# First work items of an attention block: load order of batch 1, and which engine normalises and scales the keys

### What does this kernel compute?

```python
x = layer_norm(ctx, ln_m_g, ln_m_b)          # 512 context tokens of each batch
lat = layer_norm(_layernorm(x0), ln_l_g, ln_l_b)   # its 256 latents
q = lat @ Wq
k, v = split(concat([x, lat], axis=1) @ Wkv)       # 768 keys, 16 heads of 64
attn = softmax((q @ k.T) * 64 ** -0.5)
x0 = x0 + (attn @ v) @ Wout
# then: dense-computed top-2 MoE FFN, a second cross attention, a second MoE FFN
```

### What does the change do?

The load of x for batches 1 to 3 is split: batch 1's part goes first, then batch 1's context, then the rest. VectorE does gain and bias of the keys of batches 1 to 3 straight from PSUM, twice, once with a float16 result (the high part) and once with a float32 result (`keys_affine`), in place of ScalarE's step and VectorE's rounding. Batch 3 is normalised by VectorE (`normalise_keys` on VectorE) during item 2, and batch 2 by ScalarE behind item 0 and no longer ahead of it. ScalarE rounds the queries of item 0 between the latents and the tokens of batch 1, and VectorE puts the low part of item 0's queries between the two halves of batch 2's statistics.

```diff
--- before.py
+++ after.py
@@ -169,7 +169,7 @@
 
 
 
-        x_loaded = [sem("x_loaded_first"), sem("x_loaded_rest")]
+        x_loaded = [sem("x_loaded_first"), sem("x_loaded_second"), sem("x_loaded_rest")]
         w_first_loaded, w_rest_loaded, ln_loaded = sems("w_first_loaded w_rest_loaded ln_loaded")
         ctx_loaded = [sem(f"ctx_loaded{b}") for b in range(B)]
         small_loaded = sem("small_loaded")
@@ -293,8 +293,11 @@
                 load(sp, wout_sb[:, lo:hi, :], wout_v[:, lo:hi, :], s)
 
             pair_weights(0, 1, w_first_loaded)
-            load(sp, x_cur[:, QT:NT, :], A["x"].rearrange("b (j p) d -> p (b j) d", p=P)[:, QT:NT, :], x_loaded[1])
-            for b in range(1, B):
+            x_v = A["x"].rearrange("b (j p) d -> p (b j) d", p=P)
+            load(sp, x_cur[:, QT:2 * QT, :], x_v[:, QT:2 * QT, :], x_loaded[1])
+            load(sp, ctx_sb[:, 1, :, :], ctx_v[:, 1, :, :], ctx_loaded[1])
+            load(sp, x_cur[:, 2 * QT:NT, :], x_v[:, 2 * QT:NT, :], x_loaded[2])
+            for b in range(2, B):
                 load(sp, ctx_sb[:, b, :, :], ctx_v[:, b, :, :], ctx_loaded[b])
             sp.wait_ge(ctx_loaded[1], 16)
             pair_weights(1, NPAIR, w_rest_loaded)
@@ -437,6 +440,7 @@
             def keys_low(b, k):
                 lo, hi = KEY_PARTS[k]
                 pool.wait_ge(keysT_high_ready, 2 * b + k + 1)
+                pool.wait_ge(keysT_copied, 2 * b + k + 1)
                 pool.tensor_tensor(ktl[:, b, lo:hi], early[:, b * NK + lo:b * NK + hi], kth[:, b, lo:hi],
                                    ALU.subtract).then_inc(keysT_low_ready, 1)
 
@@ -600,11 +604,9 @@
             pair_T(0)
             keys_T(0, 1)
             pair_AB(0)
-            for k in range(2):
-                normalise_keys(1, k, 3)
+            normalise_keys(1, 0, 3)
             queries_high(0)
-            for k in range(2):
-                normalise_keys(2, k, 4)
+            normalise_keys(1, 1, 3)
             for n in range(ITEMS):
                 if LAG <= n < ITEMS - 1:
                     queries_high(n + 1)
@@ -614,21 +616,17 @@
                 probs_high(n, 0)
                 if n < LAG:
                     queries_high(n + 1)
-                if n < 2:
-                    keys_T(n + 1, 0)
-                    keys_T(n + 1, 1)
                 if n >= LAG and n in pairs_T:
                     pair_T(pairs_T[n])
-                if n in (3, 4):
-                    keys_T(B - 1, n - 3)
                 if n >= LAG:
                     attended_high(n - LAG)
                 exponentials(n, 1)
                 probs_high(n, 1)
+                if n == 0:
+                    for k in range(2):
+                        normalise_keys(2, k, 4)
                 if n == 2:
                     pair_T(pairs_T[n])
-                    for k in range(2):
-                        normalise_keys(B - 1, k, B + 1)
 
             def high_weights(e):
 
@@ -811,12 +809,12 @@
                 settle()
                 nc.vector.tensor_scalar(var_e[:, lo:hi], mv[:, lo:hi, 1], eps, None, ALU.add).then_inc(s, 1)
 
-            def key_stats(b, split=False):
+            def key_stats(b, split=False, parts=(0, 1)):
 
                 lat, tok = slice(b * KT + CT, (b + 1) * KT), slice(b * KT, b * KT + CT)
 
                 def latents():
-                    dve.wait_ge(x_loaded[min(b, 1)], 16)
+                    dve.wait_ge(x_loaded[min(b, 2)], 16)
                     for j in range(QT):
                         stats_of(x_cur[:, QT * b + j, :], b * KT + CT + j)
 
@@ -836,15 +834,18 @@
                     for i in range(part.start, part.stop):
                         step(nc.vector.bn_aggr(mv[:, i, :], stats[:, i, :]))
 
-                latents()
-                if split:
-                    settle()
-                    aggregate(lat)
-                    settle()
-                    minus_means(lat)
-                    settle()
-                    latents_variance().then_inc(key_var_ready, 1)
-                tokens()
+                if 0 in parts:
+                    latents()
+                    if split:
+                        settle()
+                        aggregate(lat)
+                        settle()
+                        minus_means(lat)
+                        settle()
+                        latents_variance().then_inc(key_var_ready, 1)
+                    tokens()
+                if 1 not in parts:
+                    return
                 settle()
                 part = tok if split else slice(tok.start, lat.stop)
                 aggregate(part)
@@ -864,6 +865,24 @@
                 if low:
                     dve.wait_ge(keysT_high_ready, 2 * b + k + 1)
                     nc.vector.tensor_tensor(ktl[:, b, lo:hi], src, kth[:, b, lo:hi], ALU.subtract).then_inc(keysT_low_ready, 1)
+
+            def keys_affine(b, k):
+
+                lo, hi = KEY_PARTS[k]
+                g = 2 - 2 * k
+                dve.wait_ge(keysT_made, 2 * b + k + 1)
+                for dst, s in ((kth[:, b, lo:hi], keysT_high_ready), (early[:, b * NK + lo:b * NK + hi], keysT_copied)):
+                    nc.vector.tensor_scalar(dst, KEYS_PS[b][k], ln_cols[:, g:g + 1], ln_cols[:, g + 1:g + 2],
+                                            ALU.mult, ALU.add).then_inc(s, 1)
+
+            def normalise_keys(b, k):
+
+                dve.wait_ge(key_shift_ready, B + 1)
+                for i in (range(CT, KT), range(CT))[k]:
+                    m = b * KT + i
+                    src = ctx_sb[:, b, i, :] if i < CT else x_cur[:, QT * b + i - CT, :]
+                    nc.vector.tensor_scalar(kvf[:, b, i, :], src, mv[:, m, 0:1], rstd[:, m:m + 1],
+                                            ALU.subtract, ALU.mult).then_inc(keys_normalised, 1)
 
             def pair_AB_low(p):
                 dve.wait_ge(pair_ab_high_ready, p + 1)
@@ -906,9 +925,11 @@
             keys_high(0, 0, low=True)
             keys_high(0, 1, low=True)
             pair_AB_low(0)
-            key_stats(2)
+            key_stats(2, parts=(0,))
             queries_low(0)
+            key_stats(2, parts=(1,))
             key_stats(B - 1)
+            dve.wait_ge(ln_loaded, 64)
             for n in range(ITEMS):
                 maximum(n, 0)
                 if LAG <= n < ITEMS - 1:
@@ -916,13 +937,17 @@
                 if n in pairs_AB:
                     pair_AB_low(pairs_AB[n])
                 maximum(n, 1)
+                if n == 2:
+                    normalise_keys(B - 1, 0)
                 if n < LAG:
                     queries_low(n + 1)
                 if n < 2:
-                    keys_high(n + 1, 0)
-                    keys_high(n + 1, 1)
+                    keys_affine(n + 1, 0)
+                    keys_affine(n + 1, 1)
+                if n == 2:
+                    normalise_keys(B - 1, 1)
                 if n in (3, 4):
-                    keys_high(B - 1, n - 3)
+                    keys_affine(B - 1, n - 3)
                 if n >= LAG:
                     attended_low(n - LAG)
                 if n > LAG:
```

### What did one profiled run look like?

One profiled execution on the slowest core, in us unless ns is written; L12 is line 12 of the kernel. 1 busy time (PEld: TensorE's weight loads), 2 busy tenths in 40 slices (PEclk: granted clock), 3 DMA queues, 4 the chain that ended last, 5 costly groups with the idle time before them and its releaser, 6 DMA issues.

```text
span 509.1 us, 11530 instructions
## 1 busy us (share of the span) xinstructions
PE 471.6 (93%) x4065; PEld 354.7 (70%) x4065; DVE 379.5 (75%) x980; ACT 395.3 (78%) x768; POOL 297.0 (58%) x244
## 2 busy tenths in 40 slices
PE   6568999999999999999999999998789888999993
PEld 5346777777777777777777777795567665767773
DVE  4857667776776776776776777768978789899987
ACT  4798898998998998998998899934645658787771
POOL 3586675787888787887788888832720002241102
PEclk9699999999999999999999999998999999999998
DMA  6579999999999999999799999992000003343211
GB/s 162 159 134 193 204 199 188 189 203 192 177 224 221 208 195 224 183 209 199 170 191 186 161 189 181 184 182 84 2 2 0 2 1 84 84 105 84 43 22 44
DMA packets 252793, 72.06 MB, mean 142 GB/s; under 512 B 234320, under 2 KB 251584, under 8 KB 252736
## 3 DMA queue, kind: packets, MB, share of 16 engines
q1 hardware_dynamic: 250832, 70.67, 70.2%
q10 hardware_dynamic: 1904, 0.66, 0.5%
HBM read 12.58 MB, written 0.52 MB: 26 GB/s over the span
## 4 chain that ended last, share of the span: by engine, by line
PE 65%; DVE 10%; ACT 3%; issue 3%; POOL 1%; DVEq 0%; ACTq 0%; POOLq 0%
PE ps L1304 19%; PE ps L1322 7%; PE ps L1324 7%; PE ps L1323 7%; PE ps L1575 2%; PE ps L1577 2%; PE ps L1576 2%; PE ps L1560 2%; PE ps L1562 2%; PE ps L1561 2%; PE ps L1232 2%; PE ps L1522 1%; PE ps L1342 1%; DVE mid L1145 1%; PE ps L1344 1%
## 5 line engine op out<-in xcount | busy, mean ns | idle before, releaser
L428 POOL TENSOR_TENSOR phl<-probs,phl 128x768 f16<-128x768 f32 x128 | 210.1, 1643 | 64.3 <-ACT phl L590 63.6
L882 DVE TENSOR_REDUCE neg_max<-ps 128x1 f32<-128x768 f32 x128 | 121.7, 951 | 42.9 <-PE ps L1304 42.8
L582 ACT ACTIVATE probs<-ps,neg_max 128x768 f32<-128x768 f32 x128 | 115.6, 903 | 7.4 <-DVE neg_max L882 2.4
L1304 PE MATMUL ps<-kv,qkh 128*128 128x512 f16 (+1 forms) x512 | 105.5, 329 | 7.3 <-ACT qkh L576 4.2
L590 ACT CAST phl<-probs 128x768 f16<-128x768 f32 x128 | 106.5, 832 | 3.8
L1322 PE MATMUL ps<-ptT,kv 128*128 128x256 f16 x384 | 104.7, 273 | 0.0
L1324 PE MATMUL ps<-ptT,kv 128*128 128x256 f16 x384 | 104.7, 273 | 0.0
L1323 PE MATMUL ps<-ptT,kv 128*128 128x256 f16 x384 | 104.7, 273 | 0.0
L1304 PEld LDWEIGHTS ps<-kv,qkh 128*128 128x128 f16 x512 | 46.8, 98 | 28.7 <-ACT qkh L576 7.3
L1304 PE MATMUL ps<-kv,qkl 128*128 128x512 f16 (+1 forms) x256 | 63.2, 329 | 0.0
L423 POOL TENSOR_TENSOR rstd<-var_e,minus_half 128x4 f32<-128x4 f32 (+2 forms) x14 | 14.5, 1034 | 76.0 <-DVE var_e L812 65.0
(11 more groups left out here) (199 smaller groups left out, 957.8 us busy)
## 6 DMA issues: line engine op xcount, KB each, us to landing
ptT<-phl SPq DMA_TRANSPOSE x128, 3.5
w_in_sb<-in_L_ffn_w_in SPq DMA_DIRECT2D x16, 128.0 KB, 2.8
mid<-in_L_ffn_w_out SPq DMA_DIRECT2D x16, 128.0 KB, 2.7
w1n<-in_L_ffn_w SPq DMA_DIRECT2D x6, 256.0 KB, 3.1
w2n<-in_L_ffn_w SPq DMA_DIRECT2D x6, 256.0 KB, 3.3
w<-in_L_xattn_Wkv SPq DMA_DIRECT2D x1, 896.0 KB, 5.9
ctx_sb<-in_ctx SPq DMA_DIRECT2D x3, 256.0 KB, 7.6
w1n<-in_L_ffn_w SPq DMA_DIRECT2D x4, 128.0 KB, 2.7
```

The costliest lines, as they stand in the source:

```text
L428: pool.tensor_tensor(lo, probs[:, j, :], hi, ALU.subtract).then_inc(probs_low_ready, 1)
L582: nc.scalar.activation(probs[:, j, :], S_PS[j][:, 0:NK], ACT.Exp, bias=neg_max[:, j:j + 1], accum_out=den[:, 2 * (n % 8) + j, :]).then_inc ...
L882: nc.vector.tensor_reduce(neg_max[:, j:j + 1], S_PS[j][:, 0:NK], op=ALU.max, axis=AX.X, negate=True).then_inc(max_ready, 1)
L1304: last = mm(S_PS[j][:, lo:hi], w[:, n % 2, q], keys[:, b, lo:hi], start=start, stop=w is qkl, skip_group_check=True)
```

### How long did it take before?

| | before |
|---|---|
| median of 3 runs | 513.48 us (511.82 to 514.76) |
| profiled execution | 510.9 us, span 509.1 us |
| PE busy | 471.6 us (93%) |
| ACT busy | 395.3 us (78%) |
| DVE busy | 379.5 us (75%) |
| POOL busy | 297.0 us (58%) |
| chain that ended last | PE 65%, DVE 10%, ACT 3% |

### What was predicted before the run?

TensorE was taken to bound the attention once full; closing its last gap at 45.2 instead of 45.88 gives 0.7 us, perhaps 0.3 us more between 48 and 60 us. Forecast 512.6 us, range 510.5 to 514.4 us.

### Did it help?

Run time went up by 0.64%.

The changed kernel takes 515.55 us (median of 20 runs, 513.27 to 518.74) against 512.09 us (20 runs, 510.78 to 514.87) for the kernel before. The ratio is 1.0064, 95% interval 1.0051 to 1.0077: slower by 3.3 us by that ratio (the two medians lie 3.5 us apart), where 512.6 us (510.5 to 514.4) had been predicted.

The account below looks back on a forecast made before the run.

Parts of the forecast that it names:

- perhaps 0.3 us more: TensorE between 48 and 60 us: perhaps 0.3 us of its 0.33 us idle time goes as well.
- The start: Batch 1's load and item 0's queries: scores start some 1.9 us earlier, about 0.8 us left at the first maximum.
- What items 1 and 2 give back: ScalarE's batch 2 (about 2.4 us) and VectorE's double PSUM reads (2.2 us a batch) put item 2's maxima about 0.8 us later.
- Item 3's scores forecast at 34.5: TensorE at item 3: scores start at about 34.5 in place of 33.80.
- a stretching of this work beside GpSimd: VectorE's batch 3 and affine passes stretch, delaying maxima of items 2 to 4 by 2 us: 515.5 us; slower by over 0.5%: 0.06.
- TensorE is full from there: TensorE from item 3's scores on: full, with item 4's scores starting some 0.2 us sooner.
- The last affine step: VectorE behind item 4's maximum, which comes 0.6 us earlier than 43.43: item 0's projection starts at about 45.2, not 45.88.

Follow-up runs that it names:

- the first four experiments: Changed kernel with batch 3 back on ScalarE (1.0033), batch 3 behind the low part (1.0039), affine step back (1.0063); kernel before with batch 3 on VectorE (1.0053).
- the six other kernels: Batch 3 back 1.0033, behind low part 1.0039, kernel before with it on VectorE 1.0053, affine step back 1.0063, batches 3 and 2 back 1.0022, TensorE gaps filled 1.0049.

### Why was the prediction wrong?

The forecast was a gain of 0.7 us, perhaps 0.3 us more, most likely within 0.5% of the kernel before; the kernel became 3.3 us slower. **The main cause that the runs show is batch 3's normalising on VectorE, put between item 2's maximum and the low part of item 3's queries.** In the changed kernel that low part could have started at 33.79 and started at 35.25, because two 128x128 tiles took 2.45 us while GpSimd subtracted; TensorE stood idle for 2.81 us ahead of item 3's scores, where it had been 2.02 us. Three runs show it. With batch 3 alone put back on ScalarE the kernel took 513.22 us and its ratio to the kernel before fell from 1.0064 to 1.0033. With the same VectorE work moved behind the low part it took 513.64 us and the ratio was 1.0039. With this part alone put into the kernel before, the ratio was 1.0053 (514.13 us). So it is worth about half of the loss by the run that takes it out, and more by the run that puts it in; each of these ratios is known to about 0.2%.

Point by point:

- **The start: right in kind.** It was forecast that the split load and the earlier rounding would bring item 0's scores 1.9 us forward and its first maximum 0.8 us. Measured: 17.35 to 15.84, 1.5 us, and 19.46 to 18.73, 0.7 us.
- **What items 1 and 2 give back: right in kind.** The delays of batch 2 on ScalarE and of the affine passes (gain and bias, now done twice on VectorE) were to take back most of the start. Item 2's maxima were forecast 0.8 us late and came 0.54 us late (30.67 for 30.13) and about 0.85 us late (32.00 for 31.15). The doubled affine passes took 2.4 us a batch for 2.2 forecast, with 0.80 us for 512 columns where 0.68 us of another operation had been taken.
- **Item 3's scores forecast at 34.5: the step that failed.** They came at 35.76. Batch 3's tiles on VectorE had no term in the sum, and no reason was given for that; in front of the low part they cost 1.46 us, and 0.54 us had been lost before them, near the 0.7 us forecast. The price was in the profile before: VectorE's roundings of the keys, of the same SBUF-to-SBUF kind, took 0.42 us for 512 columns at 12.87 us, with nothing on GpSimd but six columns of the power. But two roundings at 23.45 us, of 256 and 512 columns, took 1.43 us together while GpSimd's 1.64 us subtraction ran:

```profile
12.38 1.32 POOL L423 TENSOR_TENSOR rstd<-var_e,minus_half 128x6 f32<-128x6 f32 x1 [4.53 <-DVE var_e L856]
...
12.87 0.42 DVE L863 CAST kv<-early 128x512 f16<-128x512 f32 x1
...
22.75 1.64 POOL L428 TENSOR_TENSOR phl<-probs,phl 128x768 f16<-128x768 f32 x1 [1.65 <-ACT phl L590]
...
23.45 1.43 DVE L863 CAST kv<-early 128x256 f16<-128x256 f32 x2
```

  The prediction named a stretching of this work beside GpSimd as the way to a slower kernel, up to 515.5 us, but gave slower only 6%.
- **"TensorE is full from there": wrong.** TensorE was to have no more gaps behind item 3 and to start item 4's scores 0.2 us earlier. It waited 2.81 us for item 3, and worked the next stretch (36 to 42 us) at a granted clock of 0.72, part of it at 1.2 GHz, where before it had 2.4 GHz throughout. Item 4's scores came at 41.89 for 39.39, 2.5 us late.
- **The last affine step: right that its place decides, wrong in its time.** The last affine step of the keys stands behind a maximum of item 4, ahead of item 0's projection. That projection was to start at 45.2 and started at 48.33, because the maximum ahead of the affine step began at 45.79 and not at 42.8.

Where the 3.3 us lie: in the two profiled executions 2.45 us at item 0's projection, kept by a TensorE that is 59.8 of 60 us busy behind it. The rest is less certain. Executions of the change have a lower mean granted clock (0.977 against 0.981). In executions with about the same clock, 0.977 to 0.978, the median span was 513.4 us (12 executions) against 510.6 us (6 executions, taken beside the first four experiments), so about 2.8 us are left without it. In the profiled execution a further 0.9 us came near the attention's end, where one `attend` waited for something that VectorE, named as its releaser, had finished long before, and 0.95 us more between 341 and 383 us, where the clock was 0.83 from 365 to 375 us and 1.00 in the kernel before. The profiles of the six other kernels show 0.4 to 1.1 us and 0.2 to 2.1 us at the same two places, also where ScalarE normalises batch 3; why they come is not known.

What stays open: with batch 3 back on ScalarE the kernel is still 0.33% (0.10 to 0.56%) slower than before. The first projection does not hold this rest: in the profiled execution of that kernel it came at 44.70 us, 1.18 us earlier than before. Putting batch 2 back in front of item 0 as well gave 513.46 us and no clear step; putting the affine step alone back on ScalarE gave 515.01 us, no step either. A likely reading, not shown, is that behind item 0's early start ScalarE's 2.4 us for batch 2 and VectorE's 2.4 us of affine passes lie side by side, so that taking away one shows nothing. Taking away both was not run, and neither was the new load order alone.

Why two tiles took so long: in the changed kernel each ended about 0.1 us behind one of GpSimd's subtractions (the second at 35.33, the subtraction at 35.25), in the kernel before with this part alone the pair of tiles ended at 34.26 and GpSimd's pair at 34.18, and in a pause of GpSimd two tiles took 0.59 us. The Trainium skill, page "SBUF — State Buffer", section "Who interferes with whom", says that VectorE and GpSimd share one pair of SBUF ports as an exclusive lock, and that a `tensor_scalar` in a two-port mode can be shut out for the whole of GpSimd's instruction; the traces agree. The affine passes, which read PSUM, were not stretched: all six of 512 columns took 0.80 us, some of them beside GpSimd's subtraction. The Trainium skill, page "VectorE: DVE Perf Modes", section "Why PSUM operands drop a tier", says that a PSUM operand rules the two-port modes out; the trace agrees.

### What carries over to other kernels?

When work is moved to an engine with idle time, look at what stands directly behind its new place: here two tiles hid well behind the low part of the queries and cost about 2 us of TensorE's way to the first projection in front of it, although VectorE was busy only three quarters of the time. Price an SBUF-to-SBUF pass of VectorE beside a busy GpSimd by how long GpSimd's instructions are, not by its own size; passes that read PSUM kept their length. And follow an early start down the chain before counting it: here item 0's scores came 1.5 us earlier, and item 3's high part was already 0.5 us late.

### What did the runs show of the hardware?

- VectorE's normalising of a 128x128 tile, SBUF to SBUF, took 0.33 us when GpSimd did not hold it and up to 1.67 us beside GpSimd's 1.64 us subtractions. The tiles of the changed kernel, with the minimum, median and maximum in ns and the first and last start:

```profile
L884 DVE TENSOR_SCALAR early<-ctx_sb,mv,rstd x4: 330/335/1657, 35.6 to 37.7; 128x128 f32<-128x128 f32 x4
L884 DVE TENSOR_SCALAR early<-x_cur,mv,rstd x2: 855/1264/1674, 32.9 to 33.7; 128x128 f32<-128x128 f32 x2
```

The delay fell on VectorE: from 27 to 38 us each of GpSimd's subtractions of 768 columns took 1.64 to 1.74 us.

- A long wait of TensorE was paid twice here. From item 3's to item 4's first scores the kernel before needed 5.59 us, behind a wait of 2.02 us, and the one with batch 3 behind the low part 5.64 us, behind 1.52 us; the change needed 6.13 us behind a wait of 2.81 us, and the kernel before with batch 3 on VectorE 7.18 us behind 3.79 us, both with the clock down to 1.2 GHz for part of it. The Trainium skill, page "TensorE: Matmul & The Clock Gate", section "HAM oscillation — how this bites in real kernels", describes waits between bursts of matmuls in which the clock falls, so that the next burst begins slow; these two traces agree.
